# Attention block on one core: where batch 0's norm factor is applied, how the first units' maxima are grouped, and the order of the end

## The edit

For batch 0, gamma is multiplied into the K and Q weights (w2g_t), these multiply the centred input, and VectorE multiplies the result by r; xn of batch 0 is still made, later, for the values. The two masked copies of K and Q are made from that, one Q copy now on GpSimd. The maxima products of units 0 and 1 are issued as one phase over all four row groups. In a loop step the products of both kinds alternate by token half. The value bias gets its own semaphore and is added later. The projections and values of batch 1 come one step earlier, and batch 0's values come after the first maxima. At the end, units 28 and 29 (as the code counts half units) get whole exponentials, the second norm's product of batch 2 comes before the last attention products, and the last sums use banks E.

```diff
+        FIRST = 1
         CENTRE = {1: 2, 4: 3}
         VARIANCE = {2: 2, 6: 3}
-        KQ = {2: 1, 4: 2, 8: 3}
-        VALUES = {3: 1, 6: 2, 10: 3}
-        WX, BPV, W2, JOIN = 0, 8, 9, 14
+        KQ = {1: 1, 4: 2, 8: 3}
+        VALUES = {2: 1, 6: 2, 10: 3}
+        WX, BPV, W2, JOIN = 1, 8, 9, 14
...
-        last_x1 = (last_bank[0][:, HQ:2 * HQ], M[:, 1, 0:HQ])
-        last_y = (last_bank[0][:, 3 * HQ:4 * HQ], M[:, 1, HQ:2 * HQ])
+        last_x1 = (E[:, 0, 0:HQ], E[:, 1, 0:HQ])
+        last_y = (E[:, 0, HQ:2 * HQ], E[:, 1, HQ:2 * HQ])
...
+            picks(0, 3)
+            pool.wait_ge(qraw_ok, 1)
+            pool.wait_ge(kqb_ok, 2)
+            pool.wait_ge(q2_ok, 1)
+            pool.tensor_scalar(Q2[:, 0, 1, :], kq[:, 0, 1, :], keep2[:, 1:2], qb2[:, 1:2], ALU.mult, ALU.add).then_inc(q2_ok, 1)
+            picks(3, 7)
             mask(1)
-            picks(11, len(NF4))
+            picks(7, len(NF4))
...
@@ ScalarE, front @@
...
+            act.wait_ge(pe_w, 1)
+            act.wait_ge(affine_in, 32)
+            act.activation(w2g_t[:, :, :, :], E[:, 0, 0:3 * C].rearrange("c (h p d) -> c p h d", h=NH, p=3)[:, 0:2, :, :],
+                           ACT.Identity, scale=gcol[:, 0:1]).then_inc(wg_ok, 1)
             rstd1(0)
             square1(1)
-            act.wait_ge(pe_k, 1)
+            def mask_k0(e):
+                act.activation(K1[:, 0, e, :], kq[:, 0, 0, :], ACT.Identity, bias=kb2[:, e:e + 1],
+                               scale=keep2[:, e:e + 1]).then_inc(k1_ok, 1)
+            act.wait_ge(kraw_ok, 1)
             act.wait_ge(kqb_ok, 2)
-            for e in range(2):
-                act.activation(K1[:, 0, e, :], OB[:, 0, :], ACT.Identity, bias=kb2[:, e:e + 1],
-                               scale=keep2[:, e:e + 1]).then_inc(k1_ok, 1)
+            mask_k0(0)
-            act.activation(wx_t[:, :, :].rearrange("c a o -> c (a o)"), XB[:, 0, :], ACT.Copy).then_inc(wx_ok, 1)
+            mask_k0(1)
...
+                if s == WX:
+                    act.wait_ge(pe_wx, 1)
+                    act.activation(wx_t[:, :, :].rearrange("c a o -> c (a o)"), OB[:, 0, :], ACT.Copy).then_inc(wx_ok, 1)
+                    keep_v(0, bank_v(0))
...
@@ ScalarE, end @@
...
-            half_exponentials(28, 0)
-            half_exponentials(29, 0)
+            exponentials(NU - 2)
             rstd2(1)
-            half_exponentials(30, 0)
-            half_exponentials(31, 0)
-            half_exponentials(28, 1)
-            half_exponentials(29, 1)
-            half_exponentials(30, 1)
-            half_exponentials(31, 1)
+            for h in range(2):
+                half_exponentials(2 * NU - 2, h)
+                half_exponentials(2 * NU - 1, h)
...
             last_square(0)
-            rstd2(2)
+            act.wait_ge(pe_y, L)
+            act.activation(ln2[:, 0, :], bank2(2)[:, 1, :], ACT.Ln, bias=eps2[:, 0:1]).then_inc(ln2_ok, 1)
+            last_ln(0)
             last_square(1)
+            act.wait_ge(ln2_ok, L)
+            act.activation(r2[:, 0, :], ln2[:, 0, :], ACT.Exp, scale=-0.5).then_inc(r2_ok, 1)
             last_rstd(0)
+            last_ln(1)
             last_rstd(1)
...
@@ VectorE, front @@
...
+            dve.wait_ge(sq1_ok, 1)
+            dve.tensor_copy(xc0[:, :], XA[:, 0, :]).then_inc(xc0_ok, 1)
+            dve.wait_ge(wg_ok, 1)
             dve.tensor_copy(w3_t[:, :, :, :], E[:, 0, 0:3 * C].rearrange("c (h p d) -> c p h d", h=NH, p=3)).then_inc(w_ok, 1)
             dve.wait_ge(pe_b3, 1)
-            dve.wait_ge(bin_in, 48)
-            dve.tensor_tensor(b3[:, :], E[:, 1, 0:3], bin3[:, :], ALU.add).then_inc(b3_ok, 1)
-            norm1(0)
+            dve.wait_ge(bin_in, 32)
+            dve.tensor_tensor(b3[:, 0:2], E[:, 1, 0:2], bin3[:, 0:2], ALU.add).then_inc(b3_ok, 1)
             dve.wait_ge(b3_ok, 1)
             dve.wait_ge(masks_ok, 4)
             dve.scalar_tensor_tensor(out=kb2[:, :], in0=keep2[:, :], scalar=b3[:, 1:2], in1=one2[:, :],
                                      op0=ALU.mult, op1=ALU.add).then_inc(kqb_ok, 1)
             dve.tensor_scalar(qb2[:, :], keep2[:, :], b3[:, 0:1], None, ALU.mult).then_inc(kqb_ok, 1)
-            dve.wait_ge(pe_q, 1)
+            dve.wait_ge(r1_ok, 1)
+            dve.wait_ge(pe_raw, 1)
+            dve.tensor_tensor(kq[:, 0, 0, :], OB[:, 0, :], r1[:, 0, :], ALU.mult).then_inc(kraw_ok, 1)
+            dve.wait_ge(pe_raw, 2)
+            dve.tensor_tensor(kq[:, 0, 1, :], XA[:, 0, :], r1[:, 0, :], ALU.mult).then_inc(qraw_ok, 1)
+            dve.wait_ge(qraw_ok, 1)
             dve.wait_ge(kqb_ok, 2)
-            for e in range(2):
-                dve.tensor_scalar(Q2[:, 0, e, :], XA[:, 0, :], keep2[:, e:e + 1], qb2[:, e:e + 1],
-                                  ALU.mult, ALU.add).then_inc(q2_ok, 1)
+            dve.tensor_scalar(Q2[:, 0, 0, :], kq[:, 0, 1, :], keep2[:, 0:1], qb2[:, 0:1],
+                              ALU.mult, ALU.add).then_inc(q2_ok, 1)
+            norm1(0)
...
+            for s in range(FIRST, NU):
+                if s == FIRST:
+                    maximum(0)
+                    maximum(1)
+                    turn_maxima(0)
...
-                if s in VARIANCE:
-                    norm1(VARIANCE[s])
+                if s - 1 in VARIANCE:
+                    norm1(VARIANCE[s - 1])
             block_turn(2)
             turn_back(2)
+            residual(2)
             scaled(1)
-            residual(2)
...
@@ VectorE, end @@
-                dve.wait_ge(pe_av, 9 + h)
+                dve.wait_ge(pe_av, 8 + 2 * h)
...
+            last_sum(0)
             last_x(1)
             last_scaled(1)
             last_sum(1)
-            last_sum(0)
...
@@ TensorE, products @@
+            def project_raw(dst, part):
+                return pe.matmul(dst, w2g_t[:, part, :, :].rearrange("c h d -> c (h d)"), xc0[:, :], start=True, stop=True)
+            def bias(dst, part):
+                return pe.matmul(dst, w3_t[:, part, :, :].rearrange("c h d -> c (h d)"), bcol[:, 0:1], start=True, stop=True)
...
-                if u is not None:
-                    for t in range(NT):
+                for t in range(NT):
+                    if u is not None:
...
-                if v is not None:
-                    for t in range(NT):
+                    if v is not None:
                         for k, i in enumerate(row_groups(v)):
...
+            def first_scores():
+                pe.wait_ge(k1_ok, 1)
+                pe.wait_ge(q2_ok, 1)
+                for t in range(NT):
+                    for i in range(NR):
+                        r = slice(32 * i, 32 * i + 32)
+                        last = pe.matmul(max_bank(i)[:, t * T:(t + 1) * T], Q2[r, 0, 0, t::2], K1[r, 0, 0, :],
+                                         start=True, stop=True)
+                        if t == NT - 1:
+                            last.then_inc(pe_max, 1)
...
@@ TensorE, order at the front @@
+            pe.wait_ge(jmat_ok, 1)
+            keep_warm(5, M[:, 0, 0:P])
...
+            pe.wait_ge(xc0_ok, 1)
+            pe.wait_ge(wg_ok, 1)
+            project_raw(OB[:, 0, :], 1).then_inc(pe_raw, 1)
             pe.wait_ge(w_ok, 1)
             pe.wait_ge(affine_in, 32)
-            for p in range(3):
-                last = pe.matmul(E[:, 1, p:p + 1], w3_t[:, p, :, :].rearrange("c h d -> c (h d)"), bcol[:, 0:1],
-                                 start=True, stop=True)
-            last.then_inc(pe_b3, 1)
+            bias(E[:, 1, 0:1], 0)
+            bias(E[:, 1, 1:2], 1).then_inc(pe_b3, 1)
+            project_raw(XA[:, 0, :], 0).then_inc(pe_raw, 1)
             centre(1)
-            pe.wait_ge(xn_ok, 1)
-            project(OB[:, 0, :], 0, 1).then_inc(pe_k, 1)
-            project(XA[:, 0, :], 0, 0).then_inc(pe_q, 1)
-            values(0, E[:, 0, 0:T])
             variance(1)
-            for s in range(NU):
-                scores(s)
-                if s == WX:
-                    pe.wait_ge(wproj_in, 16)
-                    pe.wait_ge(wffn_in, 16)
-                    pe.wait_ge(xn_ok, 2)
-                    turn(XB[:, 0, 0:C], wproj_n[:, :])
-                    turn(XB[:, 0, C:2 * C], wffn_n[:, :]).then_inc(pe_wx, 1)
+            for s in range(FIRST, NU):
+                if s == FIRST:
+                    first_scores()
+                else:
+                    scores(s)
...
+                if s == WX:
+                    pe.wait_ge(wproj_in, 16)
+                    pe.wait_ge(wffn_in, 16)
+                    pe.wait_ge(qraw_ok, 1)
+                    turn(OB[:, 0, 0:C], wproj_n[:, :])
+                    turn(OB[:, 0, C:2 * C], wffn_n[:, :])
+                    bias(OB[:, 1, 0:1], 2).then_inc(pe_wx, 1)
+                    pe.wait_ge(xn_ok, 1)
+                    values(0, bank_v(0))
...
@@ TensorE, order at the end @@
             feed_forward(1)
+            project_out(2)
             scores(NU + 2)
-            project_out(2)
+            centre2(2)
```

(140 more changed lines are left out.)

## What the kernel has to compute

```python
def block(x):                                   # x: 4, 128, 16, 16
    t = tokens(ln_c(x))
    t = (t - mean(t)) * rsqrt(var(t) + 1e-5) * gamma + beta
    q, k, v = split((t @ Wqkv.T + bqkv).reshape(4, 256, 8, 48))
    a = softmax(q @ k.T / 4)
    x = x + channels((a @ v) @ Wproj.T + bproj)
    t = tokens(x)
    t = t + (ln_t(t) @ dequant(qidx, scales).T) @ W.T
    return channels(t)
```

## The kernel as it stood

| what | us |
|---|---|
| median of 3 runs (65.04 to 66.73) | 65.26 |
| the profiled execution's own time | 65.06 |
| its span in the profile | 63.0 |
| TensorE matmuls busy (89% of the span, 541 instructions) | 56.2 |
| VectorE busy (63%) | 39.9 |
| ScalarE busy (53%) | 33.7 |
| GpSimd busy (46%) | 28.9 |

### Its profile

The page is one execution under the profiler, slowest core; times in us unless marked ns, Lnnn a source line. Parts: engine busy times, 40 slices in busy tenths (PEclk is TensorE's granted clock), DMA queues, the critical chain, the costliest instruction groups (busy, mean ns, idle before and its releaser), DMA issues.

```text
span 63.0 us, 1501 instructions
## 1 busy us (share of the span) xinstructions
PE 56.2 (89%) x541; PEld 38.2 (61%) x541; DVE 39.9 (63%) x100; ACT 33.7 (53%) x75; POOL 28.9 (46%) x48
## 2 busy tenths in 40 slices
PE   0998597899999999999999999999999999999700
PEld 0966374566777566666647566656756747689500
DVE  2303544998499097499894939969739924590740
ACT  5204567221876566856462743882826789325900
POOL 4912898870798899999595000322000004000400
PEclk9999999999999999999999999999999999999999
DMA  0668200000000000000000000000002000200022
GB/s 0 171 163 175 79 0 0 0 1 1 1 11 1 1 1 1 1 7 11 1 1 1 1 1 1 17 1 1 1 0 85 1 1 0 88 5 0 0 83 83
DMA packets 3406, 1.57 MB, mean 25 GB/s; under 512 B 1352, under 2 KB 3400, under 8 KB 3400
## 3 DMA queue, kind: packets, MB, share of 16 engines
q1 hardware_dynamic: 2528, 1.41, 7.9%
q10 hardware_dynamic: 840, 0.07, 1.0%
q0 software_dynamic: 32, 0.00, 0.0%
HBM read 0.92 MB, written 0.52 MB: 23 GB/s over the span
## 4 chain that ended last, share of the span: by engine, by line
PE 71%; DMA 7%; DVE 5%; ACTq 4%; ACT 4%; issue 3%; SPq 1%; DVEq 1%
PE M L616 25%; PE OB L643 8%; PE E L629 6%; PE XA L575 6%; DMA bin<-in_L_conv_bqkv_dram 4%; ACTq L267 3%; DMA Q<-mxt 2%; PE XB L673 2%; PE XB L572 2%; PE XB L669 2%; PE XA L590 2%; PE XB L566 2%; PE XA L657 2%; PE OB L657 2%; DVE xn L402 2%
## 5 line engine op out<-in xcount | busy, mean ns | idle before, releaser
L430 DVE TENSOR_REDUCE mx<-M 128x2 f32<-128x512 f32 x31 | 20.1, 681 | 5.3 <-PE M L616 5.0
L311 ACT ACTIVATE ex<-E 128x512 f32<-128x512 f32 x28 | 15.2, 595 | 11.6 <-PE E L629 11.6
L616 PE MATMUL M<-K,Q 32*128 32x256 f32 x124 | 19.2, 403 | 0.0
L629 PE MATMUL E<-Q,K 32*128 32x256 f32 x120 | 18.3, 400 | 0.1
L616 PEld LDWEIGHTS M<-K,Q 32*128 32x128 f32 x124 | 12.1, 191 | 5.5 <-issue 4.5
L629 PEld LDWEIGHTS E<-Q,K 32*128 32x128 f32 x120 | 11.6, 184 | 1.1 <-DMA Q<-mxt 0.5
L212 POOL TENSOR_SCALAR pick<-qidx_f 128x128 f32<-128x128 f32 x16 | 10.3, 644 | 1.2
L233 POOL TENSOR_TENSOR res<-yr,x 128x256 f32<-128x256 f32 x3 | 2.2, 728 | 17.1 <-DVE yr L473 17.1
L643 PE MATMUL OB<-ex,vp 128*32 128x256 f32 x96 | 6.4, 385 | 0.0
L238 POOL TENSOR_TENSOR pick<-pick 128x1024 f32<-128x1024 f32 (+3 forms) x4 | 4.8, 1206 | 0.2
L218 POOL TENSOR_SCALAR K<-kq,keep,kb 128x256 f32<-128x256 f32 x6 | 3.3, 554 | 3.0 <-ACT kq L286 3.0
(11 more groups left out here) (148 smaller groups left out, 88.4 us busy)
## 6 DMA issues: line engine op xcount, KB each, us to landing
Q<-mxt SPq DMA_DIRECT2D x32, 1.0 KB
xs<-in_x_dram SPq DMA_DIRECT2D x3, 128.0 KB, 2.9
out_dram<-res SPq DMA_DIRECT2D x3, 128.0 KB, 1.8
wqkv_n<-in_L_conv_Wqkv_dram SPq DMA_DIRECT2D x1, 192.0 KB, 2.9
out_dram<-res SPq DMA_DIRECT2D x2, 64.0 KB, 1.6
xs<-in_x_dram SPq DMA_DIRECT2D x1, 64.0 KB, 1.9
xs<-in_x_dram ACTq DMA_DIRECT2D x1, 64.0 KB, 2.2
qidx_i<-in_L_ffn_qidx_dram SPq DMA_DIRECT2D x1, 64.0 KB, 3.0
```

What stands on the lines that cost most here:

```text
L311: act.activation(ex[:, w % NE, :, :].rearrange("p t q -> p (t q)"), exp_bank(w), ACT.Exp, scale=float(D) ** -0.5).then_inc(ex_ok, 1)
L430: dve.tensor_reduce(mx[:, u % 2, :, i], max_bank(n).rearrange("p (t k) -> p t k", t=NT), AX_X, ALU.max, negate=True).then_inc(max_ok, 1)
L616: last = pe.matmul(max_bank(n + k)[:, t * T:(t + 1) * T], Q2[r, b, e, t::2], K1[r, b, e, :], start=True, stop=True)
L629: last = pe.matmul(exp_bank(w + k)[:, t * T:(t + 1) * T], K1[r, bv, ev, t * P:(t + 1) * P], Q2[r, bv, ev, :], start=True, stop=True)
```

## Measured

Change in run time: -3.6%.

The changed kernel takes 62.78 us (median of 4 runs, 62.65 to 63.08). Beside the kernel before the ratio is 0.9643, with a 95% interval of 0.9578 to 0.9708: about 2.3 us less. The ratios here leave out executions over 1.5% above the fastest of the same kernel, among them two of four of the kernel before (66.65 and 66.73 us).

What follows compares the result with a forecast made beforehand. The prediction took the chain of waits from about 9 us to 60 us to run almost wholly through TensorE. 65.26 less 1.2 (front), 0 (loop) and 0.7 (end) gave 63.4 us, range 62.3 to 64.7.

Steps and rivals of the forecast that it cites:

- the front: Start of the kernel up to the first maxima and the shared phase of units 0 and 1: 1.2 us saved.
- the loop: Loop steps: maxima and score products already start 0.03 us apart and run side by side, so alternating them brings 0.
- the end: Last attention half and last logs: centring product ahead, batch 2's exponential and the logs moved, 0.7 us saved.
- the one phase of maxima products: Kernel's start: one phase for units 0 and 1 saves a second set of eight products, 1.14 us.
- The premise that the chain of waits: From about 9 us to 60 us the waits run almost wholly through TensorE, so work removed at front or tail shortens the run.
- the wait for batch 0's norm: Kernel's start: norm of 0.48 us between factor and first projection; without it first maxima at about 9.0 us, 0.5 earlier.
- The row of small operations on VectorE: Ahead of the first maxima: bias, two small ops, two multiplies and one copy in a row, putting them at about 9.0 us.
- the 0.4 us that the prediction took back: Kernel's start: 0.4 us lost to VectorE reducing four maxima in a row and more small work on TensorE.
- the slower side: Loop: alternating makes maxima wait behind scores for a bank, giving back most of the front's 1.2 us; about 64.6 us.
- VectorE's two divisions: Kernel's tail: with the 0.70 us centring product ahead, these bind and begin about 0.35 us earlier.
- The other 0.35 us: Kernel's tail: moving batch 2's exponential and the last logs gives another 0.35 us.

## Afterwards

### Why the prediction was right, and where its steps missed

The prediction was 63.4 us, 1.9 less than before, by 1.2 us at the front, nothing in the loop and 0.7 us at the end; the time is 62.78. The traces have 1.39, 0.15 and 0.66 us of a 2.2 us shorter span. The total came out near, but not by each term.

The main cause is at the front, and there the one phase of maxima products for units 0 and 1, over four row groups at once in place of two and two. With unit 1's products put back into a phase of their own the kernel took 63.96 us, and every product from unit 2's on came 1.18 us later. The prediction had priced that phase at 1.14 us, by the duration of the eight products: TensorE was the engine that bound, so a slot taken from it is worth its full length.

The premise that the chain of waits runs almost wholly through TensorE did not hold ahead of that slot. In the kernel before, the chain from 9.6 to 11.05 us is batch 1's log, exponential and norm, and after unit 0's maxima TensorE stands idle for that norm before it turns two weight matrices:

```profile
11.20 0.31 PE L552 MATMUL XB<-ident,wproj_n 128*128 128x128 f32 x1 [0.55 <-DVE xn L402]
```

The changed kernel turns them into another bank without this wait, and batch 0's values (0.69 us), which used to run ahead of the first maxima, use that time. The prediction leaves this out; no run put the wait back alone, and the 1.18 us above were measured without it.

The second part of the front was the wait for batch 0's norm. It was predicted that the first maxima start 0.5 us earlier; they start 0.62 us earlier (8.88 against 9.50). With the norm put back ahead of the projections, and TensorE kept busy while it waits, they came 0.47 us later and the span was 0.5 us longer (0.36 and 0.4 us against another trace of the changed kernel); the medians, 63.22 and 63.19 us, could not tell it from run to run scatter. The path to the new start is not the predicted one. The row of small operations on VectorE, by which the prediction counted, ends with the Q copy at 8.49 us; TensorE is then still in batch 1's variance product, which waited 0.47 us for ScalarE's square, and the maxima follow that product.

A step that failed is the 0.4 us that the prediction took back, "because VectorE must now reduce four maxima in a row and more small work sits on TensorE". About that much was given back, 0.46 us, but by luck, as it was not lost there: with the two phases apart VectorE, after the same four reductions, idled 1.27 us for unit 2's products, so they had room. It was lost at step 4, where TensorE's second maxima product waits for the bank that VectorE's first reduction of unit 3 frees; batch 1's values, which used to stand between these products, had been moved a step ahead. This is read from the traces (with the two phases apart the same product stands 0.35 us idle behind that reduction); leaving the values where they were was not tried.

The loop was put at nothing because maxima and score products already started side by side. Nearly so: with each kind issued together again the kernel took 62.90 us and steps 5 to 15 took 25.26 us in place of 25.10. The fear behind the slower side, that alternating would make VectorE's maxima late, did not come true.

At the end, 0.35 us was to come from VectorE's two divisions beginning earlier, because the centring product ahead of the last attention half was read as a wait. It was none: the residual that it needs was done at 53.18 us, and TensorE ran attention products until the centring product began at 54.04. VectorE's second turn, at 55.46 us, shows no idle time ahead of it, so it already followed VectorE's own work on the first half, 1.28 us behind the first turn in both kernels. The divisions begin 0.06 us earlier, measured against the lead that they inherit (1.60 against 1.54): the centring product now stands ahead of all the last attention products, and from batch 1's last norm product to the first turn it takes 4.42 us in place of 4.48. The other 0.35 us, from the order of logs and exponentials, was too small: the last exponential has gained another 0.68 us (2.28 - 1.60). TensorE's order has its part in that, as the first half's variance product now starts ahead of that half's sums, at 55.19 us in place of 58.12, and the logs follow it. Of the 0.68 us, 0.3 is given back by VectorE's longer row of single sums, and 0.2 won again behind the last sum, perhaps because the two last stores no longer queue one behind the other (their sums now end 0.8 us apart, at 58.01 and 58.79). That the two errors cancel is luck. With the whole end put back the stretch from batch 1's last norm product took 13.34 us in place of 12.64, so the 0.70 us as a whole is shown in the trace (the kernel took 64.04 us, but its profiled execution was also 0.80 us late at the front, which the edit does not touch); its division among the single reorderings is read from the traces alone.

### What to carry to other kernels

Where the chain of waits runs through one engine, price a removed phase by its slot on that engine, and look at which buffers the next phase needs: work that was moved ahead may have been what covered the wait for a bank. In a tail of short operations across engines, follow one item to its last operation before giving each reordering a share; the total can be right with both shares wrong. And count the work done by a moment, not only the moment, when two traces are laid side by side.

### What the runs showed of the hardware

Products issued later can start before earlier ones. With each kind issued together, step 3 gives TensorE four maxima products (two passes each) and then four score products on other row groups; in the trace the score products' first passes start at 14.35 us, 0.02 us behind the maxima's, while the maxima's second passes start at 14.65. The Trainium skill, "TensorE: Matmul & The Clock Gate", section "The mechanism" of its part on packing small matmuls, states that matmuls keep strict program order in start and end. The trace differs in the starts, with the order taken as kernel.py issues the products, and the measurement decides: here the order among row groups was worth about 0.015 us a step.

The front's pace differed between executions. One execution with the old end ran its first products more slowly until 7.0 us, where the changed kernel's trace has full pace from 5.1 us on (1.22 against 0.70 us for the product that starts there), and was 0.80 us later from there on; the granted clock reads 1.00 in that stretch of both, so what slowed them stays open. With the norm first, one execution showed a granted clock of 0.50, or 1.2 GHz, between 8 and 10 us, after TensorE had waited 0.66 us for the normed input; with three idle products in that wait, one execution showed 1.00 there. The kernel before waits there 0.63 us and its trace shows 1.00 through the whole front, so such a wait does not always cost the clock.
